# A gated delta-rule layer and a routed expert layer: a fifth token tile, tokens gathered two blocks ahead, and a bfloat16 table for half of every expert's second layer

### What does this kernel compute?

```python
x = x + _L0_attn_ref(_layernorm(x), W_write, W_gate, W_out, W_beta, W_alpha, dt_bias, A_log)  # recurrence over chunks
x = x + _L0_ffn_ref(_layernorm(x), Wr, br, We1, be1, We2, be2)

def _L0_ffn_ref(x, Wr, br, We1, be1, We2, be2):        # H = 1024, F = 4096, 4 experts
    logits = jnp.einsum('blh,he->ble', x, Wr) + br
    top_expert = jnp.argmax(logits, axis=-1)
    mask = jax.nn.one_hot(top_expert, NUM_EXPERTS, dtype=x.dtype)
    out = jnp.zeros_like(x)
    for e in range(NUM_EXPERTS):
        h1 = jax.nn.relu(jnp.einsum('blh,hf->blf', x, We1[e]) + be1[e])
        oe = jnp.einsum('blf,fh->blh', h1, We2[e]) + be2[e]
        out = out + mask[..., e:e + 1] * oe
    return out
```

### What was edited?

A fifth token tile lies over the routing's scratch. The tokens of block b + 2 are gathered while block b runs, and those of block 2 in block 0. The table `w2b` has 2048 rows instead of 1024: chunks 4 to 7 of the second layer of all four experts, in place of chunks 0 to 7 of expert 0. It takes 32 half-chunk casts instead of 16, so that there are 48 in all instead of 32. In every block chunks 4 to 7 of the second layer come from that table in bfloat16, chunks 0 to 3 from float32; for the first block too. The weight tables are stored by chunk first and expert second.

```diff
@@ prog_sync
-    eng.wait_ge(k.sem.d_cast, 16 * 32)
+    eng.wait_ge(k.sem.d_cast, 16 * 48)
...
-    for c in range(8):
-        eng.dma_start(k.w2f(c), dr["w2b"][c * 128:(c + 1) * 128, :]).then_inc(d_v2(k, c), 16)
+    for c in range(4, 8):
+        eng.dma_start(k.w2f(c), dr["w2b"][(c - 4) * 512:(c - 4) * 512 + 128, :]).then_inc(d_v2(k, c), 16)
@@ prog_gpsimd
-    pool_casts(nc, eng, k, dr, range(4))
+    pool_casts(nc, eng, k, dr, range(6))
...
         if n < 14:
-            pool_casts(nc, eng, k, dr, range(4 + n, 5 + n))
+            pool_casts(nc, eng, k, dr, range(6 + 2 * n, 7 + 2 * n))
...
+        if n < 14:
+            pool_casts(nc, eng, k, dr, range(34 + n, 35 + n))
...
         if n < 14:
-            pool_casts(nc, eng, k, dr, range(18 + n, 19 + n))
+            pool_casts(nc, eng, k, dr, range(7 + 2 * n, 8 + 2 * n))
...
     gather_bias2(nc, eng, k, dr, 0, last_bias)
+    for c in range(4):
+        nc.gpsimd.indirect_dma_start(out=k.w2f(c), out_offset=None, in_=dr["we2t"][:], in_offset=rows_at(k.widx_u[:, 0, c + 4:c + 5]),
+                                     bounds_check=last_weight, oob_is_err=False).then_inc(d_v2(k, c), 16)
     for u in range(2):
         gather_rows(nc, eng, k, dr, 1, u, last_token)
     gather_bias1(nc, eng, k, dr, 1, last_bias)
     g.memset(k.x2g(3, 0), 0.0)
-    g.memset(k.x2g(3, 1), 0.0).then_inc(k.sem.s_clr, 1)
+    g.memset(k.x2g(3, 1), 0.0)
+    g.memset(k.x2g(4, 0), 0.0)
+    g.memset(k.x2g(4, 1), 0.0).then_inc(k.sem.s_clr, 1)
     eng.wait_ge(k.sem.s_clr, 2)
     for b in range(NB):
         for c in range(8):
-            if b >= 1 and b + 1 < NB and c in (2, 4):
+            if b + 2 < NB and c in (2, 4):
                 eng.wait_ge(k.sem.s_h1, 32 * b + 4 * c + 2)
                 if b >= 3:
-                    eng.wait_ge(d_y(k, (b + 1) % 4), 32 * ((b - 3) // 4 + 1))
-                gather_rows(nc, eng, k, dr, b + 1, c // 2 - 1, last_token)
+                    eng.wait_ge(d_y(k, (b + 2) % 5), 32 * ((b - 3) // 5 + 1))
+                gather_rows(nc, eng, k, dr, b + 2, c // 2 - 1, last_token)
...
-                nc.gpsimd.indirect_dma_start(out=k.w2f(c), out_offset=None, in_=dr["we2t"][:], in_offset=rows_at(k.widx_u[:, b + 1, c:c + 1]),
+                nc.gpsimd.indirect_dma_start(out=k.w2f(c), out_offset=None, in_=dr["we2t" if c < 4 else "w2b"][:], in_offset=rows_at(k.widx_u[:, b + 1, (c + 4) % 8:(c + 4) % 8 + 1]),
                                              bounds_check=last_weight, oob_is_err=False).then_inc(d_w2(k, c), 16)
@@ pool_casts
     for i in halves:
-        a, to = ("we1t", "w1b") if i < 16 else ("we2t", "w2b")
-        c, lo = i // 2 % 8, i % 2 * 2048
-        eng.dma_start(dr[to][c * 128:(c + 1) * 128, lo:lo + 2048], dr[a][c * 128:(c + 1) * 128, lo:lo + 2048]).then_inc(k.sem.d_cast, 16)
+        if i < 16:
+            a, to, row, here = "we1t", "w1b", i // 2 * 512, i // 2 * 128
+        else:
+            a, to, row, here = "we2t", "w2b", (i - 16) // 2 * 128, (i - 16) // 2 * 128
+        lo = i % 2 * 2048
+        eng.dma_start(dr[to][here:here + 128, lo:lo + 2048], dr[a][row:row + 128, lo:lo + 2048]).then_inc(k.sem.d_cast, 16)
@@ build_nc
-    dr["w2b"] = nc.dram_tensor("w2b", [1024, 4096], BF16, kind="Internal").ap()
+    dr["w2b"] = nc.dram_tensor("w2b", [2048, 4096], BF16, kind="Internal").ap()
```

More of the change, by code:

```diff
@@ L83, in host_shared @@
     d["we1t"] = np.ascontiguousarray(
-        we1.reshape(4, 8, 128, 8, 512).transpose(0, 3, 2, 1, 4).reshape(4096, 4096))
+        we1.reshape(4, 8, 128, 8, 512).transpose(3, 0, 2, 1, 4).reshape(4096, 4096))
     we2 = np.asarray(inputs["L0_ffn_We2"])
     d["we2t"] = np.ascontiguousarray(
-        we2.reshape(4, 8, 4, 128, 1024).transpose(0, 1, 3, 2, 4).reshape(4096, 4096))
+        np.roll(we2.reshape(4, 8, 4, 128, 1024).transpose(1, 0, 3, 2, 4), 4, axis=0).reshape(4096, 4096))
     d["be1t"] = np.ascontiguousarray(
@@ L110, in d_xg @@
 def d_xg(k, slot):
-    return (k.sem.d_xg0, k.sem.d_xg1, k.sem.d_xg2, k.sem.d_xg3)[slot]
+    return (k.sem.d_xg0, k.sem.d_xg1, k.sem.d_xg2, k.sem.d_xg3, k.sem.d_xg4)[slot]
 def d_y(k, slot):
-    return (k.sem.d_y0, k.sem.d_y1, k.sem.d_y2, k.sem.d_y3)[slot]
+    return (k.sem.d_y0, k.sem.d_y1, k.sem.d_y2, k.sem.d_y3, k.sem.d_y4)[slot]
 def d_be1(k, i):
@@ L249, in alloc @@
     k.rtmp = lambda lo, n: rtm[:, lo:lo + n]
-    k.ohp = bf(2048).rearrange("p (t c) -> p t c", c=128)
+    ohp = bf(2048)
+    k.ohp = ohp.rearrange("p (t c) -> p t c", c=128)
+    at4 = k.at - 4104
+    xg4 = arena[:, at4:at4 + 4104].bitcast(F32)
     k.oha = bf(16 * 66).rearrange("p (t c) -> p t c", c=66)
@@ L259, in alloc @@
     xg3 = fl(2052)
-    k.x2g = lambda slot, u, lo=0, hi=1026: (xg3 if slot == 3 else xg)[:, (slot % 3 * 2 + u) * 1026 + lo:(slot % 3 * 2 + u) * 1026 + hi]
+    k.x2g = lambda slot, u, lo=0, hi=1026: (xg, xg3, xg4)[max(slot - 2, 0)][:, ((slot if slot < 3 else 0) * 2 + u) * 1026 + lo:((slot if slot < 3 else 0) * 2 + u) * 1026 + hi]
     assert k.at <= NA, k.at
@@ L470, in prog_gpsimd @@
         scatter_rows(nc, eng, k, out_d, NB - 1, u, last_token)
-    for slot in range(4):
-        eng.wait_ge(d_y(k, slot), 32 * ((NB + 3 - slot) // 4))
+    for slot in range(5):
+        eng.wait_ge(d_y(k, slot), 32 * ((NB + 4 - slot) // 5))
 def sc_kind(k, kind, n):
@@ L529, in gather_rows @@
 def gather_rows(nc, eng, k, dr, b, u, last_token):
-    nc.gpsimd.indirect_dma_start(out=k.x2g(b % 4, u), out_offset=None, in_=dr["x2d"][:],
+    nc.gpsimd.indirect_dma_start(out=k.x2g(b % 5, u), out_offset=None, in_=dr["x2d"][:],
                                  in_offset=rows_at(k.slot_u[:, 2 * b + u:2 * b + u + 1]),
-                                 bounds_check=last_token, oob_is_err=False).then_inc(d_xg(k, b % 4), 16)
+                                 bounds_check=last_token, oob_is_err=False).then_inc(d_xg(k, b % 5), 16)
 def gather_bias1(nc, eng, k, dr, b, last_bias):
@@ L546, in scatter_rows @@
     nc.gpsimd.indirect_dma_start(out=out_d[:], out_offset=rows_at(k.slot_u[:, 2 * b + u:2 * b + u + 1]),
-                                 in_=k.x2g(b % 4, u, 0, 1024), in_offset=None,
-                                 bounds_check=last_token, oob_is_err=False).then_inc(d_y(k, b % 4), 16)
+                                 in_=k.x2g(b % 5, u, 0, 1024), in_offset=None,
+                                 bounds_check=last_token, oob_is_err=False).then_inc(d_y(k, b % 5), 16)
 def prog_tensor(nc, eng, k):
@@ L1085, in prog_vector @@
             for jh in range(2):
-                y = k.x2g(b % 4, u, jh * 512, jh * 512 + 512)
+                y = k.x2g(b % 5, u, jh * 512, jh * 512 + 512)
                 v.tensor_add(y, pk[4 + u * 2 + jh][:, 0:512], y).then_inc(k.sem.s_y, 1)
@@ L1447, in vector_route @@
     v.memset(chg[:, 0:1], 0.0)
-    v.tensor_scalar(wb, be, 1024.0, None, ALU.mult)
+    v.tensor_scalar(wb, be, 128.0, None, ALU.mult)
     v.tensor_scalar(k.bidx_u[:], be, 128.0, rt[:, 158:159], ALU.mult, ALU.add)
@@ L1454, in vector_route @@
     eng.drain()
-    v.tensor_tensor(k.widx_u[:], wb[:, :, None].broadcast_to([128, NB, 8]), rt[:, 136:144][:, None, :].broadcast_to([128, NB, 8]), ALU.add).then_inc(k.sem.s_wdx, 1)
+    v.scalar_tensor_tensor(k.widx_u[:], rt[:, 128:136][:, None, :].broadcast_to([128, NB, 8]), 2.0, wb[:, :, None].broadcast_to([128, NB, 8]), ALU.mult, ALU.add).then_inc(k.sem.s_wdx, 1)
 def vector_tokens(nc, eng, k, b):
@@ L1465, in vector_tokens @@
     for u in range(2):
-        x = k.x2g(b % 4, u, 0, 1024)
+        x = k.x2g(b % 5, u, 0, 1024)
         op = v.tensor_add(x, x, k.be2g)
@@ L1700, in scalar_tokens @@
 def scalar_tokens(nc, eng, k, b):
-    eng.wait_ge(d_xg(k, b % 4), 32 * (b // 4 + 1))
+    eng.wait_ge(d_xg(k, b % 5), 32 * (b // 5 + 1))
     for u in range(2):
-        nc.scalar.activation(k.xh(u), k.x2g(b % 4, u, 0, 1024), AF.Identity, bias=k.x2g(b % 4, u, 1024, 1025),
-                             scale=k.x2g(b % 4, u, 1025, 1026)).then_inc(k.sem.s_xh, 1)
+        nc.scalar.activation(k.xh(u), k.x2g(b % 5, u, 0, 1024), AF.Identity, bias=k.x2g(b % 5, u, 1024, 1025),
+                             scale=k.x2g(b % 5, u, 1025, 1026)).then_inc(k.sem.s_xh, 1)
 def build_nc(T):
```

### Where does the old version spend its time?

The page is one execution under the profiler, slowest core; times in us unless marked ns, Lnnn a source line. Parts: engine busy times, 40 slices in busy tenths (PEclk is TensorE's granted clock), DMA queues, the critical chain, the costliest instruction groups (busy, mean ns, idle before and its releaser), DMA issues.

```text
span 1264.0 us, 22848 instructions; the slowest of 8 cores (1231.9 to 1264.0 us)
## 1 busy us (share of the span) xinstructions
PE 998.1 (79%) x8188; PEld 690.3 (55%) x8188; DVE 418.7 (33%) x933; ACT 483.3 (38%) x948; POOL 425.0 (34%) x484
## 2 busy tenths in 40 slices
PE   1535776778877888549999997999389983999995
PEld 0423554556555565437667583758157651858572
DVE  6566667777677565320101101010010101010100
ACT  2424755557666676124223140414023320415130
POOL 4160372237228341133334332343124330343300
PEclk9956888899999999659999998999789995999998
DMA  5649536345743863894016996699939996010000
GB/s 138 101 94 121 71 39 114 68 67 78 107 73 72 101 97 82 190 324 153 23 35 107 188 232 146 109 177 182 181 85 174 174 169 150 18 36 17 30 1 0
DMA packets 49804, 136.67 MB, mean 108 GB/s; under 512 B 23152, under 2 KB 24096, under 8 KB 41504
## 3 DMA queue, kind: packets, MB, share of 16 engines
q0 software_dynamic: 39616, 94.29, 45.2%
q1 hardware_dynamic: 9936, 40.39, 11.2%
q10 hardware_dynamic: 144, 0.53, 0.1%
HBM read 427.84 MB, written 36.72 MB: 368 GB/s over the span
## 4 chain that ended last, share of the span: by engine, by line
PE 64%; DVE 9%; DMA 7%; issue 6%; ACT 5%; another core or an unknown queue 3%; DVEq 2%; POOL 1%; ACTq 0%; POOLq 0%; SPq 0%
PE pq L936 23%; PE pq L952 21%; DMA arena<-x2d,slot_u 7%; PE pq L811 4%; PE pq L756 4%; DVE arena L1226 2%; PE pq L905 2%; PE pq L896 1%; DVE arena L1101 1%; PE pq L965 1%; ACT arena L1617 1%; PE pq L691 1%; PE pq L695 1%; ACT arena L1642 1%
## 5 line engine op out<-in xcount | busy, mean ns | idle before, releaser
L952 PE MATMUL pq<-arena 128*128 128x512 bf16 x1408 | 314.6, 383 | 0.9 <-DMA arena<-we2t,widx_u 0.9
L936 PE MATMUL pq<-arena 128*128 128x256 bf16 x2816 | 312.0, 274 | 0.9 <-DVE arena L1463 0.9
L1567 ACT ACTIVATE arena<-pq,arena 128x256 bf16<-128x256 f32 x352 | 166.6, 473 | 349.6 <-PE pq L936 347.0
L936 PEld LDWEIGHTS pq<-arena 128*128 128x128 bf16 x2816 | 276.9, 98 | 36.5 <-issue 1.2
L952 PEld LDWEIGHTS pq<-arena 128*128 128x128 bf16 x1408 | 138.2, 99 | 164.5 <-issue 9.0
L1463 DVE COPY arena<-pq 128x1024 bf16<-128x1024 bf16 x22 | 15.2, 692 | 511.8 <-PE pq L965 511.8
L457 POOL DMA_INDIRECT arena<-we2t,widx_u x80 | 79.6, 996 | 224.0 <-PE pq L952 217.3
L452 POOL DMA_INDIRECT arena<-we1t,widx_u x80 | 79.2, 990 | 174.4 <-PE pq L936 158.9
L491 POOL TENSOR_TENSOR arena<-arena 128x1024 bf16<-128x1024 bf16 x16 | 31.4, 1963 | 212.6 <-PE pq L744 204.2
L1703 ACT ACTIVATE arena<-arena 128x1024 bf16<-128x1024 f32 x22 | 26.0, 1231 | 152.0 <-DMA arena<-x2d,slot_u 152.0
L965 PE MATMUL pq<-sb_c_identb,arena 128*128 128x128 bf16 x176 | 15.4, 239 | 72.3 <-ACT arena L1703 71.2
(11 more groups left out here) (229 smaller groups left out, 1388.9 us busy)
## 6 DMA issues: line engine op xcount, KB each, us to landing
arena<-x SPq DMA_DIRECT2D x29, 512.0 KB, 5.1
w1b<-we1t POOLq DMA_DIRECT2D x16, 512.0 KB
w2b<-we2t POOLq DMA_DIRECT2D x16, 512.0 KB
arena<-w1b SPq DMA_DIRECT2D x8, 1024.0 KB, 25.4
arena<-w2b SPq DMA_DIRECT2D x8, 1024.0 KB, 15.5
x2d<-arena SPq DMA_DIRECT2D x15, 513.0 KB, 11.7
arena<-wwT POOLq DMA_DIRECT2D x1, 2048.0 KB, 19.1
arena<-woT POOLq DMA_DIRECT2D x1, 2048.0 KB, 19.1
```

The costliest lines, as they stand in the source:

```text
L936: mm = nc.tensor.matmul(pk[i % 3][:, 0:256], k.w1(c)[:, kc, fi * 128:(fi + 1) * 128], k.xhT(b % 2)[:, kc, :], start=(kc == 0), stop=(kc == ...
L952: mm = nc.tensor.matmul(pk[4 + u * 2 + jh][:, 0:512], k.h1(c * 4 + fs)[:, u * 128:(u + 1) * 128], k.w2(c)[:, fs, jh * 512:(jh + 1) * 512], ...
L1567: s.activation(k.h1(f), k.pk[(b * 32 + f) % 3][:, 0:256], AF.Relu, bias=k.be1g(b % 2)[:, f:f + 1]).then_inc(k.sem.s_relu, 1)
```

### What were the times without the change?

| | before |
|---|---|
| median of 3 runs | 1261.64 us (1259.7 to 1343.6) |
| the profiled execution | 1265.53 us |
| its span, slowest core | 1264.0 us (cores 1231.9 to 1264.0) |
| PE busy | 998.1 us (79%) |
| ACT, POOL, DVE busy | 483.3, 425.0, 418.7 us |
| q0 (software queue) | 94.29 MB, 45.2% of 16 engines' span |

### Did it help?

The kernel now needs 3.4% less time.

| | before | after |
|---|---|---|
| runs | 1257.1, 1259.7, 1261.6, 1343.6 us (median 1260.67) | 1212.6, 1220.8, 1259.5, 1293.5 us (median 1240.13) |
| ratio of the times | | **0.9663, 95% interval 0.9617 to 0.9708**, so about 1218 us |
| profiled execution | 1265.53 us | 1212.58 us |
| span of the slowest core, all cores | 1264.0 us, 1231.9 to 1264.0 | 1211.0 us, 1202.5 to 1211.0 |
| first matmul of block 0 to the end of the span, by core | 676.6 to 706.8 us | 637.9 to 643.3 us |

What follows compares the result with a forecast made beforehand. From 557 us eleven blocks of TensorE matmuls were held up by tokens queued behind weights on full DMA engines. Waits, slow matmuls and costs summed as 1262 - 60 - 4 + 3 + 5 + 3 = 1209 us; predicted 1208 us, 1193 to 1236.

Steps and rivals of the forecast that it cites:

- The three waits go: From 557 us, TensorE's three waits, 60.0 us in all, for ScalarE and late token rows were to vanish.
- slow matmuls: Behind the three waits, matmuls at a lowered clock were to speed up, saving some 4 us.
- 3 us for weights: Allowance for new TensorE waits for second-layer weights, over the three expert loads together.
- The weights fit only as bfloat16: Today's expert load would overrun by up to 14 us; with four bfloat16 chunks it takes 83 to 105 us and fits.
- The casts cost 5 us: Ahead of 500 us, sixteen more casts add 100 us of DMA work; bursts delay rows of x by 5 us.
- The first block costs 3 us: In the first block, four chunks from the float32 table and the tokens queued behind them cost 3 us.
- The cores end together: Other cores wait 42 to 69 us for tokens, get shorter by about as much, and should end together.
- The sum: All terms for the whole kernel: 1262 - 60 - 4 + 3 + 5 + 3 = 1209 us.
- The rival: Casts fill DMA engines in the recurrence, 16 steps lose 3 us each, loads stall 20 us: about 1270 us; slower 0.03.

### Why was the prediction right, and where it was off?

**What made the kernel faster.** Late tokens. The kernel before gathered the next block's tokens behind the weights of a new expert, on DMA engines that were full; TensorE waited 32 to 60 us for them from block 1 on, in three pieces. With the gathers moved one block ahead and nothing else, the ratio was 0.9727; with the bfloat16 chunks and the old gathers, 0.9795; with both, 0.9663. The two overlap (2.7% and 2.1% alone, 3.4% together), because both work on one quantity: how long the queue is when something in it is needed. Moving the gathers alone left 1.9 to 14.8 us of waiting for weights, which the shorter load then removed. The price of the table, some 6 us before block 0, takes back much of that: the intervals of 0.9727 (0.9684 to 0.9769) and 0.9663 (0.9617 to 0.9708) overlap, so in the time the table's own share is not clear of noise.

The order of service agrees with the Trainium skill, "DMA: Bandwidth & Descriptors", section "Two DMAs through the same engine are not ordered": descriptors of one queue of an engine start in order. By that rule a gather behind weights waits for them; the gather took 48.2 us on core 3, and 35.1 us with the chunks ahead of it lighter.

**The three waits go: right.** The forecast took 60 us of waits and 4 us of slow matmuls off the slowest core and gave back 3 us for weights, 61 us. Measured from block 0's first matmul to the end, 706.8 us became 639.4: 67.4 us. Nothing was given back (no wait for weights), and 0.9 us of old waits for weights went too. The rest, 6.5 us, fits the slow matmuls, which were put too low: behind the three waits 16 matmuls took 5.43, 4.46 and 5.63 us instead of 3.45, which is 5.2 us and not 4, and the 8 transposes ahead of them took 1.01 us together instead of 0.45, another 1.7 us over the three waits that the forecast left out. TensorE's granted clock was 0.92 in the two stretches with the long waits and is 1.00 now (1.00 is the 2.4 GHz level).

**The weights fit only as bfloat16: right, the overrun was put too high.** I said that today's load would run over by up to 14 us, and that four chunks at half the time would make it fit. With the gathers moved and all chunks float32, one load made TensorE wait 10.0 us at most (core 0); the core that waited longest in all had 14.8 us, over two loads (8.0 and 6.8). The last chunk of one of these landed some 61 us after its issue, on DMA engines that were full. A bfloat16 chunk took about 3.2 us where a float32 one took 6.2. With the second half of every later load left out, the stage took 637.4 to 638.7 us; the changed kernel has 637.9 to 639.4 on seven of eight cores. No shorter load would help it further.

**The casts cost 5 us: slightly low.** The routing's matmuls began 6.0 us later in the mean over the cores and 8.7 us later on the slowest. Three profiles with 32 casts have 541.5, 540.3 and 543.3 us, three with 48 have 547.6, 548.3 and 548.8: 6.5 us. I had put the cost down to traffic. On four cores the full casts, added to the kernel before, made the routing 7.0 us later; sixteen casts of next to no data made it 3.2 us later, but kernels that are the same program up to there differ by 3.3 us on these cores. So traffic is most likely the larger part, and whether issuing the casts costs anything is open. The forecast took 6.2 us for each cast by counting the whole queue's time as that of 27 casts; 14 more of them in the same 400 us raised the queue's share from 42.2% to 61.1%, which is 5.4 us each. (The engines were 56% busy there, all queues together, not 58%.)

**The first block costs 3 us: not settled.** On the slowest core block 0 began 5.7 us later in relation to the routing, on the mean core 1.8 us. More than that is in one place: VectorE stood idle for 7.6 us between the two copies of the transposed tokens, where it had been 1.3 us, 6.3 us more, and the trace puts that down to an unknown queue. What held it is open. The mean says nothing for the four gathers: two kernels that are the same program up to there differed by 2.6 us in this distance, and with the four gathers the means were 18.1 and 16.5 us, without them 16.3, 15.0, 17.6 and 16.7 us. So no run shows the 3 us; only core 2 of this one profile had them.

**The cores end together: right.** Their spans went from 1231.9 to 1264.0 us to 1202.5 to 1211.0 us, since those that had waited most gained most. The waits of 42 to 69 us that I gave for the other cores counted block 0's wait of some 10 us, which the change leaves alone; what could go was 32.0 to 56.6 us, and the stretch from block 0 on became 38.3 to 59.0 us shorter on these cores.

**The sum.** The profiled execution fell by exactly the forecast 53 us (1265.5 to 1212.6), as the terms that were too small on both sides cancelled (6.4 us more gained, 6.4 us more lost). That it came out to the microsecond is luck. The ratio gives some 1218 us against the 1208 predicted, inside the range of 1193 to 1236. Part of the difference is that the profiled execution before was itself 4 us above the median I started from, so that 53 us less ends at 1212.6 us. The rest is the second run in the ratio, of 1220.8 us, in which cores 4 and 5 had a clock of 0.91 instead of 0.93. The interval of the ratio, 1212 to 1224 us, leaves out 1208.

**The rival** (the casts fill the DMA engines and the weight loads stall, 1270 us) came true in its direction only. The software queue went from 42.2% to 61.1% of the engines in the recurrence, the routing came 6 us later, not 48, and no weight load stalled.

### What carries over to other kernels?

Before a small transfer that everything waits for, count what stands ahead of it in its queue, not how early it is issued: a gather of half a megabyte took 48 us behind weights here. When such a wait is removed, the next user of the same queue takes its place, so do the sum for the last chunk of the load as well: when it is issued, how long the whole load takes, when it is needed. Two remedies for one queue don't add in full: here 2.7% and 2.1% made 3.4%.

### What was not expected of the hardware?

- The rate of the bfloat16 chunks varies more than that of the float32 ones: in the first load core 2 wrote up to 428 GB/s (view of the queues, 760 to 860 us, 2.5 us a slice), core 3 in a later one 321 to 346. Float32 chunks stay near 170, as in the second half of this row.

```profile
GB/s 216 369 428 423 413 391 292 86 7 0 7 0 0 7 0 0 159 51 0 154 161 154 164 154 167 213 167 161 174 177 228 218 170 177 177 167 177 170 184 164
```

  The Trainium skill, "DMA: Bandwidth & Descriptors", section "Where 436 GB/s comes from", gives 435 GB/s as the ceiling of the ports and about 358 GB/s as a core's share of HBM. The trace's peak of 428 lies just under the first and passes the second.

  What sets the two rates no run tested, but the trace of the changed kernel points at one neighbour (slices of 1 us, each core's time counted from its own first instruction). From 764 to 774 us core 2 wrote 394 to 442 GB/s, while core 3 was between loads and cores 0, 1, 4 and 7 were loading. In its next load, from 891 to 900 us, core 2 wrote 270 to 385 with core 3 loading too, and 418 to 435 from 901 to 904 us, when core 3 had stopped. Core 1 went from 307 to 418 GB/s at 780 us, in the slice in which core 0's load ended. So a bfloat16 load may be faster while the neighbour, core 0 for core 1 or core 3 for core 2, is quiet.

- With the sixteen extra casts on the kernel before, and the second stage untouched, the cores reached it at 541 to 564 us instead of 540 to 545, and TensorE's token waits fell (core 2: 60.0 to 43.8 us). That neighbours out of step load faster would fit: cores 2 and 3 reached it 15 us apart, and their waits fell by 16 and 18 us; with the sixteen casts of next to no data they reached it together and their waits fell by 3 and 5 us. No run tests it by itself.

- Kernels that are the same program up to the routing reach it, in the mean of eight cores, at 541.5, 540.3 and 543.3 us. A difference of 3 us there, such as that of the sixteen DMAs of almost no data, needs more than one profile of each kernel.
